# Six slots, three additions and a power: the second half of a windowed-attention block with a mixture of experts

## The chip, the cores and the metric

The program runs on all 8 cores of one Trainium2 chip. Every core computes 256 of the 2048 tokens by itself; no core waits for another. A core has five engines with a queue of instructions each: TensorE (PE; its weight loads are listed as PEld), VectorE (DVE), ScalarE (ACT), GpSimd (POOL) and SyncE (SP), which issues most transfers. The engines meet only through semaphores: an instruction waits until a counter has a value, and adds one to a counter when it is done. The metric is the time in microseconds (us) of the slowest core.

## What is computed

`xn` is the layer norm of the tokens. Two branches start from it, and their results are added to the input.

```python
# branch 1: attention over 38 offsets, then a feed-forward layer
xn1 = ln(xn, ln1_g, ln1_b)
q, k, v = split(xn1 @ qkv_w + qkv_b)                     # 16 heads of 8
scores[d] = (q * shift(k, d)).sum() * 8**-0.5 + pos_bias # d in 0..32, 48, 64, 96, 128, 192
alpha = softmax(scores)                                  # over the offsets
flat = sum(alpha[d] * shift(v, d))
gate = sigmoid(xn1 @ gate_w + gate_b)
x1 = xn + (flat * gate) @ out_w + out_b
h2 = ln(x1, ln2_g, ln2_b)                                # (x1 - mean) * rsqrt(var + 1e-5) * g + b
y1 = x1 + gelu(h2 @ fc1_w + fc1_b) @ fc2_w + fc2_b

# branch 2: 8 experts, the best 2 per token
w = top2(softmax(xn @ router_weight.T + router_bias))
g, u = split(xn @ gate_up_proj[e] + gate_up_bias[e])
act = (clip(u, -7, 7) + 1) * min(g, 7) * sigmoid(1.702 * min(g, 7))
y2 = sum(w[e] * (act @ down_proj[e] + down_bias[e]))

out = x + y1 + y2
```

## The kernel before, in words

A core holds its 256 tokens as two tiles of 128 and a halo of 256 tokens ahead of them. There is no loop over data; every engine's order of work is written out by hand, and the stages overlap because each engine takes another's work in between.

The attention is done in two parts. The *near* part (offsets 0 to 32) is made of products on PE over blocks of 32 tokens; it ends in `near_values`, four blocks, whose sum lies in PSUM (`O_NEAR`), each after a transpose of the weights on DVE (`near_transpose`). The *far* part (48, 64, 96, 128, 192) is elementwise: for each tile `prod` holds five slots, one per offset, of 16 heads with 8 products and a ninth column. `far_scores(t)` on POOL multiplies queries and shifted keys; `far_score_sum(t)` on DVE adds them up to scores; the maximum is joined with the near part's, which PE brings into token order (`maxima_to_tokens`, from `nmax_m` of POOL); ScalarE takes the exponentials, which go into the ninth column; `far_values` multiplies the slots by shifted values, some on DVE and some on POOL. Then near and far are added, and `o` is the sum divided by its ninth column.

`o` is transposed on PE and gated (`mix_t`); the output projection (`attn`) gives the residual `x1`; its mean and variance (`stats2`) give the root `rs` and the normed `z2`; PE transposes it, DVE and ScalarE scale one half each (`h2_t`); `fc1`, called the first product, GELU on ScalarE, and `fc2`, the second product, follow.

Between these steps the experts are served. For each expert `e`: `experts_in(e)` on PE (two products), `up_out` and `glu_out` on ScalarE, `clip(e)` of the one on POOL or DVE, `times_gate(e)` on DVE (the gate: both multiplied), `times_weight(e)` on POOL (the multiply by the router's weight) and `experts_out(e)` on PE, which adds all eight into one bank. The second product stands behind the last of them in PE's queue, and the output is the sum of that bank, the second product and `base`.

## Time and profile before

| What | Value |
|---|---|
| Times of the runs shown | 46.15, 46.64, 47.77 us; median 46.64 |
| Profiled execution | 46.09 us |
| Its span, slowest core (core 4) | 44.2 us; the eight cores 43.7 to 44.2 |
| Busy: PE / DVE / ACT / POOL | 36.7 / 32.5 / 28.4 / 23.0 us |
| Chain that ended last, by engine | DVE 40%, PE 21%, ACT 14%, issue 8%, DMA 7%, POOL 4% |
| Granted PE clock | full over the whole span |

The span runs from a core's first to its last instruction; the time of an execution is 1.9 us longer. Busy times overlap between engines, so the chain says more than they do: it goes back from the last instruction, at each step to what released it. An operation's row has its start, its length, the engine, the line of the kernel, and what it writes and reads. Operations on one engine overlap by some 0.08 us where nothing holds the second one.

### The profile page before, as it was taken

The numbers are of one execution on the slowest core, as the hardware profiler recorded it, in microseconds if no ns is written. First come the engines' busy times: TensorE is split into PE (matmuls) and PEld (weight loads), VectorE is DVE, ScalarE is ACT, GpSimd is POOL, SyncE is SP. The second block draws the span as 40 slices with busy tenths as digits, with TensorE's granted clock in tenths as the row PEclk, the third lists the DMA queues.
The fourth block names the chain that finished last, engine by engine and source line by source line (L and its number), as shares of the span: only waits on it lengthen the run. The fifth ranks groups of instructions, "written<-read, shape, count | busy, mean of one in ns | idle before, by whom it ended". The sixth has DMA issues, their size and how long they took to land.

```text
span 44.2 us, 1055 instructions; the slowest of 8 cores (43.7 to 44.2 us)
## 1 busy us (share of the span) xinstructions
PE 36.7 (83%) x370; PEld 26.3 (60%) x370; DVE 32.5 (74%) x88; ACT 28.4 (64%) x67; POOL 23.0 (52%) x43
## 2 busy tenths in 40 slices
PE   0999589999996999499999959979988828999800
PEld 0323046788884868099698449837953224889600
DVE  2003995799979799999689699999999998304310
ACT  0940339799599579999930999993991864690000
POOL 5700429975008899899997440007799266500000
PEclk9999999999999999999999999999999999999999
DMA  0399279898829996698314995740000000000021
GB/s 0 55 331 242 52 214 242 161 188 239 348 101 209 260 250 117 145 278 209 125 51 159 282 297 161 104 145 30 9 0 0 0 0 0 7 15 0 0 70 49
DMA packets 3622, 5.69 MB, mean 129 GB/s; under 512 B 528, under 2 KB 2592, under 8 KB 3616
## 3 DMA queue, kind: packets, MB, share of 16 engines
q1 hardware_dynamic: 3328, 5.42, 48.4%
q10 hardware_dynamic: 288, 0.20, 1.5%
q8 instruction: 3, 0.05, 0.7%
q14 instruction: 3, 0.02, 0.3%
HBM read 4.55 MB, written 0.14 MB: 106 GB/s over the span
## 4 chain that ended last, share of the span: by engine, by line
DVE 40%; PE 21%; ACT 14%; issue 8%; DMA 7%; POOL 4%; POOLq 0%; DVEq 0%
DMA xo<-in_x_own 7%; PE ps L937 4%; PE ps L946 4%; ACT vbd L432 4%; ACT prob L411 4%; DVE th L588 3%; DVE prod L650 3%; PE ps L836 3%; DVE kvf L551 2%; ACT prob L402 2%; DVE kbd L545 2%; PE ps L744 2%; DVE z L706 2%; DVE sfar L631 2%; PE ps L823 2%
## 5 line engine op out<-in xcount | busy, mean ns | idle before, releaser
L312 POOL TENSOR_TENSOR act_w<-th,w_rep 128x256 f32<-128x256 f32 x8 | 6.2, 786 | 6.6 <-DVE th L588 6.6
L823 PE MATMUL ps<-xn_t,gu 128*128 128x256 f32 x32 | 8.0, 389 | 0.0
L823 PEld LDWEIGHTS ps<-xn_t,gu 128*128 128x128 f32 x32 | 5.7, 189 | 0.7
L731 PE MATMUL ps<-warm 128*128 128x512 bf16 x12 | 4.5, 536 | 1.2 <-DVE warm L491 1.2
L836 PE MATMUL ps<-act_w,down_sb 128*128 128x256 f32 x16 | 4.7, 399 | 0.3 <-POOL act_w L312 0.2
L787 PE MATMUL ps<-kbd,qm 128*128 128x256 f32 x16 | 3.9, 388 | 0.4 <-ACT ps L357 0.4
L588 DVE SCALAR_TENSOR_TENSOR th<-th,up 128x256 f32<-128x256 f32 x8 | 4.1, 546 | 0.1
L424 ACT ACTIVATE up<-ps,up_bias 128x256 f32<-128x256 f32 x8 | 3.7, 482 | 0.8 <-PE ps L823 0.8
L418 ACT ACTIVATE th<-ps,wa 128x256 f32<-128x256 f32 x8 | 3.7, 494 | 0.0
L836 PEld LDWEIGHTS ps<-act_w,down_sb 128*128 128x128 f32 x16 | 2.7, 189 | 1.7 <-POOL act_w L312 1.5
L731 PEld LDWEIGHTS ps<-warm 128*128 128x128 bf16 x12 | 1.5, 132 | 3.4 <-issue 1.6
L787 PEld LDWEIGHTS ps<-kbd,qm 128*128 128x128 f32 x16 | 2.9, 189 | 1.0 <-ACT qm L386 0.6
L298 POOL TENSOR_TENSOR prod<-q_tok,kvf 128x640 f32<-128x640 f32 x2 | 3.1, 1550 | 0.2 <-DMA kvf<-kvf 0.2
L573 DVE STREAM_TRANSPOSE prob_t<-prob 128x512 f32<-128x512 f32 x4 | 2.8, 694 | 0.4 <-ACT prob L411 0.4
L874 PE MATMUL ps<-vbd,prob_t 128*32 128x36 f32 x128 | 2.3, 200 | 0.7 <-ACT vbd L432 0.7
L874 PEld LDWEIGHTS ps<-vbd,prob_t 128*32 128x32 f32 x128 | 2.0, 112 | 1.3 <-ACT vbd L432 1.0
L562 DVE TENSOR_REDUCE nmax<-ps 128x8 f32<-128x512 f32 x4 | 2.7, 669 | 0.0
L503 DVE BATCH_NORM_STATS2 stats<-xo 128x6 f32<-128x128 f32 x2 | 0.5, 286 | 2.9 <-DMA xo<-in_x_own 2.9
L402 ACT ACTIVATE prob<-prob 128x512 f32<-128x512 f32 x3 | 1.9, 631 | 0.8 <-DVE prob L567 0.7
L473 ACT ACTIVATE hid<-ps,wa 128x256 f32<-128x256 f32 x4 | 1.8, 473 | 0.8 <-PE ps L937 0.8
L357 ACT COPY ps<-ca 128x512 f32<-128x512 f32 x4 | 2.2, 594 | 0.0
L330 POOL TENSOR_SCALAR up<-up 128x256 f32<-128x256 f32 x2 | 2.1, 1066 | 0.2
(137 smaller groups left out, 84.3 us busy)
## 6 DMA issues: line engine op xcount, KB each, us to landing
gu<-in_gate_up SPq DMA_DIRECT2D x2, 512.0 KB, 9.0
w_rep<-w_rows SPq DMA_DIRECT2D x2, 512.0 KB, 5.9
kvf<-kvf SPq DMA_DIRECT2D x3, 192.0 KB, 3.0
down_sb<-in_down SPq DMA_DIRECT2D x1, 512.0 KB, 7.0
fc_sb<-in_fc SPq DMA_DIRECT2D x2, 256.0 KB, 6.6
ca<-in_first_consts SPq DMA_DIRECT2D x1, 256.0 KB, 6.0
wa<-in_w_first SPq DMA_DIRECT2D x1, 211.0 KB, 3.5
cl<-in_late_consts SPq DMA_DIRECT2D x1, 196.0 KB, 6.9
```

The source lines that it names most:

```text
L298: P.tensor_tensor(heads_prod[:, t], q_tok[:, t, :].rearrange("p (h d) -> p h d", d=HD).unsqueeze(1).to_broadcast([128, NFAR, HEADS, HD]), ...
L312: P.tensor_tensor(act_w[:, e, :], th[:, e, :], w_rep[:, e, :], ALU.mult).then_inc(S["act_done"], 1)
L402: A.activation(prob[:, b, :], prob[:, b, :], ACT.Exp).then_inc(S["near_exp"], 1)
L418: A.activation(th[:, e, :], bank(B_GU[e % len(B_GU)], 0, OWN), ACT.Gelu_apprx_sigmoid, bias=col(C_GU + 2 * e)).then_inc(S["th_done"], 1)
L424: A.activation(up[:, e, :], bank(B_GU[e % len(B_GU)], OWN, 2 * OWN), ACT.Identity, bias=up_bias[:, e:e + 1]).then_inc(S["u_done"], 1)
L573: V.transpose(prob_t[:, SC_BLOCKS * b:SC_BLOCKS * b + SC_BLOCKS].rearrange("p s g w -> p (s g w)"), prob[:, b, :]).then_inc(S["probt_done" ...
L588: V.scalar_tensor_tensor(out=th[:, e, :], in0=th[:, e, :], scalar=TOP, in1=up[:, e, :], op0=ALU.min, op1=ALU.mult).then_inc(S["gu_act"], 1)
L731: last = E.matmul(bank(b), warm[:, 0:128], warm[:], start=True, stop=True, skip_group_check=True)
L787: last = E.matmul(sc[b][:, i].rearrange("p g w -> p (g w)"), qm[:, s].rearrange("p j r -> p (j r)"), kbd[:, :, BLOCK * s:BLOCK * s + WINDO ...
L823: last = E.matmul(bank(B_GU[e % len(B_GU)], OWN * half, OWN * half + OWN), gu[:, e, INNER * half:INNER * half + INNER], xn_t[:], start=Tru ...
L836: return E.matmul(bank(B_ACC, 0, OWN), down_sb[:, e, :], act_w[:, e, :], start=False, stop=(e == EXPERTS - 1), skip_group_check=True)
L874: last = E.matmul(O_NEAR[32 * g:32 * g + 32, t, VB * hg:VB * hg + VB], prob_t[:, s, hg, BLOCK * half:BLOCK * half + BLOCK], vbd[:, s + hal ...
```

## The change

Seven things are changed; what is computed stays the same.

- `prod` has six slots per tile instead of five. The near part is written into the sixth, and three additions over both tiles at once (slots 0 to 2 with 3 to 5, then 1 and 2 into 0) replace a reduction on DVE, two additions, and five products on PE (`far_sum`).
- POOL multiplies the far values of slots 2 to 4 of tile 0 and no longer 3 and 4; its second `far_scores` stands ahead of `nmax_m`.
- POOL clips experts 0 to 3 instead of 0 and 1.
- On DVE, the fourth `near_transpose` moves behind the exponents' shift. On PE, `near_values(3)` moves behind `experts_in(3)`, `maxima_to_tokens` comes before it, and `experts_in(7)` moves behind the output projection.
- The residual stands on DVE behind the third gate, not the fifth.
- The root is a power on POOL (exponent -0.5) instead of ScalarE's square root and DVE's reciprocal, and it stands in POOL's queue behind the multiply of expert 1.
- `experts_out` of 4 to 7 stands behind the first product; before, 6 and 7.

```diff
-POOL_CLIPS = 2
+POOL_CLIPS = 4
...
-        prod = sb("prod", [128, OWN_TILES, NFAR, HEADS, HD + 1])
-        heads_prod = prod[:, :, :, :, 0:HD]
+        prod = sb("prod", [128, OWN_TILES, NFAR + 1, HEADS, HN])
+        heads_prod = prod[:, :, 0:NFAR, :, 0:HD]
...
# POOL
+                P.memset(root[:], -0.5).then_inc(S["root_exp"], 1)
...
-                def far_values():
+                def far_values(t, f):
                     pool.wait_ge(S["far_exp"], 1)
-                    P.tensor_tensor(heads_prod[:, 0, 3:5],
+                    P.tensor_tensor(heads_prod[:, t, f:NFAR],
...
                 far_scores(0)
+                far_scores(1)
                 pool.wait_ge(S["near_max"], SC_BANKS)
                 P.tensor_tensor(nmax_m[:].rearrange("p s g j -> p (s g) j"),
...
-                far_scores(1)
-
-                for e in range(POOL_CLIPS):
...
-                pool.wait_ge(S["sfar_done"], 1)
-                far_values()
-                for e in range(EXPERTS):
+                clip(0)
+                far_values(0, 2)
+                for e in range(1, POOL_CLIPS):
+                    clip(e)
+                times_weight(0)
+                times_weight(1)
+                pool.wait_ge(S["root_exp"], 1)
+                pool.wait_ge(S["stats2"], 1)
+                link(P.tensor_scalar(var2[:], mv[:, 0:OWN_TILES, 1], EPS, None, ALU.add))
+                P.tensor_tensor(rs[:, 0, 0:OWN_TILES], var2[:], root[:], ALU.pow).then_inc(S["rs2_done"], 1)
+                for e in range(2, EXPERTS):
                     times_weight(e)
# ACT
-                A.activation(scratch[:, 3:4], warm[:, 0:1], ACT.Sqrt)
-
-                act.wait_ge(S["stats2"], 1)
-                A.activation(sd[:, 0, 0:OWN_TILES], mv[:, 0:OWN_TILES, 1], ACT.Sqrt, bias=EPS
-                             ).then_inc(S["sd2_done"], 1)
                 A.activation(scratch[:, 2:3], warm[:, 0:1], ACT.Gelu)
# DVE
                 far_score_sum(0)
-                near_transpose(3)
                 far_score_sum(1)
...
                 V.tensor_tensor(expo[:, :, NFAR, :], nall[:], N_TOK, ALU.subtract).then_inc(S["expo_sh"], 1)
-                clip(2)
+                near_transpose(3)
                 dve.wait_ge(S["far_exp"], 1)
...
-                far_values(0, 3)
                 far_values(1, NFAR)
+                far_values(0, 2)
...
-                V.tensor_tensor(o_sum[:], O_NEAR.rearrange("p t (h n) -> p t h n", n=HN),
+                V.tensor_tensor(prod[:, :, NFAR], O_NEAR.rearrange("p t (h n) -> p t h n", n=HN),
...
-                V.tensor_reduce(ofar[:], prod[:, 1].rearrange("p f h n -> p h n f"), AX.X, ALU.add).then_inc(S["ofar_done"], 1)
...
-                V.tensor_tensor(o_sum[:, 0], o_sum[:, 0], FAR_SUM.rearrange("p (h n) -> p h n", n=HN), ALU.add
-                                ).then_inc(S["o_add"], 1)
-                dve.wait_ge(S["ofar_done"], 1)
-                V.tensor_tensor(o_sum[:, 1], o_sum[:, 1], ofar[:], ALU.add).then_inc(S["o_add"], 1)
-                clip(3)
...
+                dve.wait_ge(S["far_pv"], OWN_TILES)
+                dve.wait_ge(S["far_pv_pool"], 1)
+                V.tensor_tensor(prod[:, :, 0:3], prod[:, :, 0:3], prod[:, :, 3:6], ALU.add).then_inc(S["o_add"], 1)
+                for i in (1, 2):
+                    dve.wait_ge(S["o_add"], i)
+                    V.tensor_tensor(prod[:, :, 0], prod[:, :, 0], prod[:, :, i], ALU.add).then_inc(S["o_add"], 1)
...
-                clip(4)
                 times_gate(2)
-                times_gate(3)
-                times_gate(4)
                 dve.wait_ge(S["xnb_done"], 1)
                 dve.wait_ge(S["attn_ps"], 1)
...
                 last.then_inc(S["stats2"], 1)
-                clip(5)
-                clip(6)
-                dve.wait_ge(S["sd2_done"], 1)
-                V.reciprocal(rs[:, 0, 0:OWN_TILES], sd[:, 0, 0:OWN_TILES]).then_inc(S["rs2_done"], 1)
-                times_gate(5)
+                times_gate(3)
+                clip(4)
+                dve.wait_ge(S["stats2"], 1)
                 dve.wait_ge(S["rs2_done"], 1)
...
-                times_gate(6)
+                times_gate(4)
                 dve.wait_ge(S["z2_tr"], 1)
...
+                clip(5)
+                times_gate(5)
+                clip(6)
+                times_gate(6)
                 clip(7)
                 times_gate(7)
# PE
                 near_values(2)
-                near_values(3)
                 maxima_to_tokens()
                 experts_in(3)
+                near_values(3)
                 experts_in(4)
                 open_sum()
-                far_sum()
...
                 last.then_inc(S["o_tr"], 1)
-                experts_in(7)
...
                 last.then_inc(S["attn_ps"], 1)
+                experts_in(7)
                 E.matmul(bank(B_ACC, 0, OWN), outw[:], mix_t[:], start=False, stop=False, skip_group_check=True)
-                for e in range(5):
+                for e in range(3):
                     experts_out(e)
...
-                experts_out(5)
+                experts_out(3)
...
-                for e in range(6, EXPERTS):
+                for e in range(4, EXPERTS):
                     last = experts_out(e)
```

How POOL's queue moves, from the second score product to the end. `prod<-q_tok,kvf` is a score product, `up<-up` a clip, `prod<-prod,kvf` the value product, `act_w<-th,w_rep` the multiply of one expert. Before:

```order
L298 TENSOR_TENSOR prod<-q_tok,kvf 128x80x8 [waits far_shift,far_ev,qtok_done]
L322 TENSOR_TENSOR nmax_m<-nmax,wa 128x128 [waits near_max]
L298 TENSOR_TENSOR prod<-q_tok,kvf 128x80x8 [waits far_shift,far_ev,qtok_done]
L330 TENSOR_SCALAR up<-up 128x256 [waits u_done] x2
L304 TENSOR_TENSOR prod<-prod,kvf 128x32x8 [waits far_exp,sfar_done]
L312 TENSOR_TENSOR act_w<-th,w_rep 128x256 [waits wrep_in0,gu_act] x4
L312 TENSOR_TENSOR act_w<-th,w_rep 128x256 [waits wrep_in1,gu_act] x4
```

All eight multiplies stand in one piece there, behind everything else. In the changed kernel, over the same stretch:

```order
L298 TENSOR_TENSOR prod<-q_tok,kvf 128x80x8 [waits far_shift,far_ev,qtok_done] x2
L324 TENSOR_TENSOR nmax_m<-nmax,wa 128x128 [waits near_max]
L331 TENSOR_SCALAR up<-up 128x256 [waits u_done]
L305 TENSOR_TENSOR prod<-prod,kvf 128x48x8 [waits far_exp]
L331 TENSOR_SCALAR up<-up 128x256 [waits u_done] x3
L313 TENSOR_TENSOR act_w<-th,w_rep 128x256 [waits wrep_in0,gu_act] x2
L342 TENSOR_SCALAR var<-mv 128x2 [waits stats2,root_exp]
L343 TENSOR_TENSOR rs<-var,root 128x2 [waits pool_chain]
L313 TENSOR_TENSOR act_w<-th,w_rep 128x256 [waits wrep_in0,gu_act] x2
L313 TENSOR_TENSOR act_w<-th,w_rep 128x256 [waits wrep_in1,gu_act] x4
```

The two rows of the root now stand between the multiplies of experts 1 and 2, and the instruction that waits for `stats2` has six multiplies behind it.

How DVE's queue moves from the gating of the attention (`mix_t`) on. `th<-th,up` is a gate, `up<-up` a clip, `x<-ps,xn_b` the residual, `z<-x,mv,rs` a normalised half, `h_t` the scaled half. Before:

```order
L682 SCALAR_TENSOR_TENSOR mix_t<-ps,wa,gate_t 128x256 [waits o_tr,gate_done]
L578 TENSOR_SCALAR up<-up 128x256 [waits u_done]
L588 SCALAR_TENSOR_TENSOR th<-th,up 128x256 [waits u_clip,th_done] x3
L690 TENSOR_TENSOR x<-ps,xn_b 128x256 [waits attn_ps,xnb_done]
...
L578 TENSOR_SCALAR up<-up 128x256 [waits u_done] x2
L702 RECIPROCAL rs<-sd 128x2 [waits sd2_done]
L588 SCALAR_TENSOR_TENSOR th<-th,up 128x256 [waits u_clip,th_done]
L706 TENSOR_SCALAR z<-x,mv,rs 128x128 [waits rs2_done]
```

Three gates and a clip stand ahead of the residual here. In the changed kernel, from the same place to the last gate:

```order
L684 SCALAR_TENSOR_TENSOR mix_t<-ps,wa,gate_t 128x256 [waits o_tr,gate_done]
L593 SCALAR_TENSOR_TENSOR th<-th,up 128x256 [waits u_clip_pool,th_done]
L689 TENSOR_TENSOR x<-ps,xn_b 128x256 [waits attn_ps,xnb_done]
...
L593 SCALAR_TENSOR_TENSOR th<-th,up 128x256 [waits u_clip_pool,th_done]
L583 TENSOR_SCALAR up<-up 128x256 [waits u_done]
L703 TENSOR_SCALAR z<-x,mv,rs 128x128 [waits rs2_done,stats2]
...
L593 SCALAR_TENSOR_TENSOR th<-th,up 128x256 [waits u_clip,th_done]
L707 TENSOR_SCALAR h_t<-ps,wa 128x128 [waits z2_tr]
```

One gate is left ahead of the residual; behind the scaled half, clip and gate of experts 5, 6 and 7 follow, which the diff shows.

## Rows read from the trace of the kernel before

**Rows 1.** Chain of waits, core 4: start us, length us, engine, tile, line.

```profile
22.25 0.91 DVE sfar L631
...
25.33 1.30 DVE prod L650
...
35.14 1.01 DVE z L706 x2
...
37.23 1.96 PE ps L937 x8
39.20 0.86 PE ps L836 x4
40.06 1.80 PE ps L946 x16
```

**Rows 2.** Timeline, POOL, 19 to 26 us: start, length, engine, line, operation.

```profile
19.83 0.41 POOL L322 TENSOR_TENSOR nmax_m<-nmax,wa 128x128 f32<-128x128 f32 x1
20.19 1.54 POOL L298 TENSOR_TENSOR prod<-q_tok,kvf 128x640 f32<-128x640 f32 x1
...
24.97 0.98 POOL L304 TENSOR_TENSOR prod<-prod,kvf 128x256 f32<-128x256 f32 x1 [0.93 <-ACT prod L455]
```

**Rows 3.** Timeline, DVE, 23 to 29 us.

```profile
23.65 0.19 DVE L642 TENSOR_TENSOR nall<-ps,nfar 128x32 f32<-128x32 f32 x1
...
24.86 0.56 DVE L650 TENSOR_TENSOR prod<-prod,kvf 128x384 f32<-128x384 f32 x1 [0.35 <-ACT prod L455]
...
26.55 0.44 DVE L659 TENSOR_TENSOR o_sum<-ps,expo 128x288 f32<-128x288 f32 x1
...
28.44 0.31 DVE L669 TENSOR_TENSOR o_sum<-o_sum,ofar 128x144 f32<-128x144 f32 x1
...
28.86 0.35 DVE L672 RECIPROCAL linv<-o_sum 128x32 f32<-128x32 f32 x1
```

**Rows 4.** Timeline: projection, residual, lone output, root, and a small operation.

```profile
30.86 0.71 PE L920 MATMUL ps<-outw,mix_t 128*128 128x128 f32 x4
...
33.13 0.41 DVE L690 TENSOR_TENSOR x<-ps,xn_b 128x256 f32<-128x256 f32 x1
...
33.84 0.70 PE L836 MATMUL ps<-act_w,down_sb 128*128 128x256 f32 x2 [0.17 <-POOL act_w L312]
...
34.38 0.20 ACT L465 ACTIVATE sd<-mv 128x2 f32<-128x2 f32 x1 [0.99 <-DVE mv L697]
...
4.80 0.24 POOL L245 TENSOR_SCALAR q_scale<-wa 128x4 f32<-128x4 f32 x1 [2.87 <-DMA wa<-in_w_first]
```

**Rows 5.** Timeline, DVE and POOL, 29 to 39 us: instructions that overlap.

```profile
29.66 0.42 DVE L588 SCALAR_TENSOR_TENSOR th<-th,up 128x256 f32<-128x256 f32 x1
30.15 1.57 POOL L312 TENSOR_TENSOR act_w<-th,w_rep 128x256 f32<-128x256 f32 x2 [4.20 <-DVE th L588]
31.06 0.94 DVE L588 SCALAR_TENSOR_TENSOR th<-th,up 128x256 f32<-128x256 f32 x1
...
35.30 0.76 POOL L312 TENSOR_TENSOR act_w<-th,w_rep 128x256 f32<-128x256 f32 x1 [0.82 <-DVE th L588]
35.40 0.74 DVE L706 TENSOR_SCALAR z<-x,mv,rs 128x128 f32<-128x128 f32 x1
...
38.04 0.73 POOL L312 TENSOR_TENSOR act_w<-th,w_rep 128x256 f32<-128x256 f32 x1 [0.76 <-DVE th L588]
```

**Rows 6.** Timeline, DVE and POOL, 15 to 16 us.

```profile
14.96 0.21 POOL L282 TENSOR_TENSOR rank<-equal 128x16 f32<-128x16 f32 x1
15.13 0.73 POOL L286 TENSOR_TENSOR base<-xt_sb,xn_t 128x256 f32<-128x256 f32 x1
15.21 0.69 DVE L614 SCALAR_TENSOR_TENSOR rank<-rank,logit 128x16 f32<-128x16 f32 x1 [0.27 <-POOL rank L282]
```

**Rows 7.** Timeline, core 0: a clip on POOL and an addition on DVE.

```profile
22.67 1.06 POOL L330 TENSOR_SCALAR up<-up 128x256 f32<-128x256 f32 x1
23.45 0.33 DVE L643 TENSOR_TENSOR expo<-sfar,nall 128x160 f32<-128x160 f32 x1
```

More of the change, by code:

```diff
@@ L100, in build @@
         gate_bias = sb("gate_bias", [128, 1])
+        var2 = sb("var2", [128, OWN_TILES])
+        root = sb("root", [128, OWN_TILES])
         stats = sb("stats", [128, TILES, 6])
@@ L325, in _, with clip @@
                                 ).then_inc(S["nmask_done"], 1)
-                far_scores(1)
-                for e in range(POOL_CLIPS):
+                def clip(e):
                     pool.wait_ge(S["u_done"], e + 1)
@@ L454, in _ @@
                 act.wait_ge(S["expo_sh"], 1)
[L455 removed]
+                A.activation(prod[:, :, 0:NFAR, :, HD], expo[:, :, 0:NFAR, :], ACT.Exp).then_inc(S["far_exp"], 1)
                 A.activation(expo[:, :, NFAR, :], expo[:, :, NFAR, :], ACT.Exp).then_inc(S["expo_done"], 1)
@@ L653, in far_values @@
                                     ).then_inc(S["far_pv"], 1)
-                far_values(0, 3)
                 far_values(1, NFAR)
+                far_values(0, 2)
                 dve.wait_ge(S["expo_done"], 1)
                 dve.wait_ge(S["o_ps"], 1)
-                V.tensor_tensor(o_sum[:], O_NEAR.rearrange("p t (h n) -> p t h n", n=HN),
+                V.tensor_tensor(prod[:, :, NFAR], O_NEAR.rearrange("p t (h n) -> p t h n", n=HN),
                                 expo[:, :, NFAR, :].unsqueeze(3).to_broadcast([128, OWN_TILES, HEADS, HN]), ALU.mult
                                 ).then_inc(S["near_part"], 1)
-                dve.wait_ge(S["far_pv"], 2)
-                V.tensor_reduce(ofar[:], prod[:, 1].rearrange("p f h n -> p h n f"), AX.X, ALU.add).then_inc(S["ofar_done"], 1)
                 dve.wait_ge(S["near_part"], 1)
-                dve.wait_ge(S["far_sum_ps"], 1)
-                V.tensor_tensor(o_sum[:, 0], o_sum[:, 0], FAR_SUM.rearrange("p (h n) -> p h n", n=HN), ALU.add
-                                ).then_inc(S["o_add"], 1)
-                dve.wait_ge(S["ofar_done"], 1)
-                V.tensor_tensor(o_sum[:, 1], o_sum[:, 1], ofar[:], ALU.add).then_inc(S["o_add"], 1)
-                clip(3)
-                dve.wait_ge(S["o_add"], 2)
-                V.reciprocal(linv[:], o_sum[:, :, :, HD]).then_inc(S["linv_done"], 1)
+                dve.wait_ge(S["far_pv"], OWN_TILES)
[4 more added lines that the diff above has]
+                    V.tensor_tensor(prod[:, :, 0], prod[:, :, 0], prod[:, :, i], ALU.add).then_inc(S["o_add"], 1)
+                dve.wait_ge(S["o_add"], 3)
+                V.reciprocal(linv[:], prod[:, :, 0, :, HD]).then_inc(S["linv_done"], 1)
                 dve.wait_ge(S["linv_done"], 1)
                 for t in (1, 0):
-                    V.tensor_tensor(o[:, t, :].rearrange("p (h d) -> p h d", d=HD), o_sum[:, t, :, 0:HD],
+                    V.tensor_tensor(o[:, t, :].rearrange("p (h d) -> p h d", d=HD), heads_prod[:, t, 0],
                                     linv[:, t, :].unsqueeze(2).to_broadcast([128, HEADS, HD]), ALU.mult
@@ L837, in experts_out @@
                                     stop=(e == EXPERTS - 1), skip_group_check=True)
-                def far_sum():
-                    pe.wait_ge(S["expo_sh"], 1)
-                    pe.wait_ge(S["far_pv"], 1)
-                    pe.wait_ge(S["far_pv_pool"], 1)
-                    for f in range(NFAR):
-                        last = E.matmul(FAR_SUM, ident, prod[:, 0, f].rearrange("p h n -> p (h n)"), start=(f == 0),
-                                        stop=(f == NFAR - 1), skip_group_check=True)
-                    last.then_inc(S["far_sum_ps"], 1)
                 def weights_to_rows():
@@ L922, in _ @@
                 last.then_inc(S["attn_ps"], 1)
+                experts_in(7)
                 E.matmul(bank(B_ACC, 0, OWN), outw[:], mix_t[:], start=False, stop=False, skip_group_check=True)
-                for e in range(5):
+                for e in range(3):
                     experts_out(e)
+                pe.wait_ge(S["u_done"], 5)
+                pe.wait_ge(S["th_done"], 5)
                 pe.wait_ge(S["z2_done"], OWN_TILES)
```

18 lines of the change are left out of this document (6 added, 12 removed).

## The prediction

> **What bounds the kernel now.** I read the chain of waits first, because it says which engine's work ended last in each stage; then the timelines of GpSimd (POOL) and VectorE (DVE) from 19 us on, where the change acts; then single instructions of those two that overlap; and one pair on another core. All times are us from the span's start, on the profiled core.
>
> The chain shows three stages. From 22 to 29 us DVE finishes the far part of the attention: score sums, value products, sums, normalisation [rows 1, 3]. From 30 to 36 the chain runs through DVE alone: the second norm's mean and variance are there when the root begins at 34.38, its last normalised half (L706) at 36.15 [rows 1, 4]. From 37.23 TensorE (PE) bounds: eight passes of the first product (1.96), two experts' outputs (0.86), sixteen passes of the second product (1.80) [rows 1].
>
> One more thing must be seen, since the new order depends on it: **DVE and POOL take turns.** A gate on DVE (two SBUF operands, 256 elements) takes 0.42 alone. The one that starts at 31.06, while POOL multiplies, takes 0.94 and ends at 32.00, 0.28 after the pair of multiplies ends at 31.72 [rows 5]. The second half of L706 starts at 35.40, during the multiply of 35.30 to 36.06, and ends at 36.14, 0.08 after it [rows 5]. It holds the other way: POOL's value product at 24.97, started during DVE's first one, ends 0.53 after that [rows 2, 3]. And who comes behind in POOL's own queue beats the engine that waits for POOL's result: L282 ends at 15.17, its reader on DVE starts at 15.21, but POOL's next instruction (15.13) has the turn, and a 16-element instruction lasts 0.69 [rows 6].
>
> **Step 1, scores.** POOL's second score product stands directly behind the first, where L322 was: it starts at 19.83 and not 20.19, and ends at 21.37 [rows 2]. DVE's second score sum no longer stands behind the fourth transpose; it runs from 21.40 for 0.9 instead of from 22.25 [rows 1, 3]. L322 (0.41) now ends at about 21.75, and PE reads it after one block of near values, not two, so its maxima come at about 22.75, just when the sum's maximum is ready. So L642 starts at 22.78 against 23.65: **0.87 earlier**. PE's part of that is an estimate; if it comes late, rival D holds. The fourth transpose moves behind the exponents' shift, where DVE waited for ScalarE anyway, and its reader on PE has until 25.8.
>
> **Step 2, far values.** The exponentials end at 23.95. DVE takes tile 1 first (640 elements; by 384 in 0.56 and 144 in 0.31 an element costs 1.04 ns, so 0.82): until 24.80. POOL's three slots (384 elements instead of 256) wait for that. Two cost 0.53 from DVE's end, and 640 elements 1.54 [rows 2], so I take 0.82: until 25.61. DVE's last two slots wait for POOL, until 25.89, against 26.63. Gain left: 0.74.
>
> **Step 3, the sum.** The near part (0.44) ends at 26.25. Gone are the reduction (L663), two additions of 144 and five products on PE. Three additions replace them, each waiting for the last: 864 elements (0.31 + 720 x 1.04 ns = 1.06) and twice 288 (0.46), with 0.03 between: 2.07, until 28.32. The reciprocal starts there against 28.86 [rows 3]. I charge 0.05 for the added waits: **0.48 gained** at the normalised output. The two clips taken from DVE here and POOL's three more clips are free if clips do not take turns: on core 0 DVE's L643 (160 elements, two SBUF operands) starts at 23.45 inside a clip that ends at 23.73 and takes 0.33, which is what its size costs (0.31 + 16 x 1.04 ns) [rows 7]. The Trainium skill (GPSIMD Engine Reference, "Key points") says that GpSimd shares its SBUF interfaces with VectorE and contends with DVE instructions that have two SBUF inputs. It makes no exception for a one-input clip; by that, the clips would hold up the additions, and the time would be that of rival C.
>
> **Step 4, residual.** The output projection starts at 30.38 instead of 30.86 and takes 0.71 [rows 4]; the eighth expert's products stand behind it now. DVE has one gate before the residual, not a clip and three gates. That gate waits out POOL's first multiply and ends at 30.8, so L690 waits for PE only: 31.11 against 33.13. From its start to the statistics' use is 1.25 [rows 4], 1.22 to their end: 32.33. **2.0 gained.**
>
> **Step 5, root.** Away go ScalarE's root, one table load and DVE's reciprocal. POOL, idle by then, does 0.08 of wake-up (a gate's end to the multiply that waits for it, 30.08 to 30.15 [rows 5]), a small addition (0.24, as L245 [rows 4]), a link of 0.09, and the power. No row shows a power. Below it cannot cost less than POOL's 16-element product, 0.21 [rows 6]; above, I bound it by POOL's costliest elementwise instruction here, 1.54 for 640 elements [rows 2]. With two elements per partition it is nearer to the first: 0.35. The root is there at **T = 33.1** (32.95 to 34.3).
>
> **Step 6, the queue behind the root.** POOL is in order, so multiplies 2 to 7, each 0.73 alone [rows 6], now stand behind the power; before, the gates of five experts came ahead of the residual and only three behind it. By the turns: multiply 2 has the port until T+0.69, as in rows 6; L703's first half until T+0.78; multiply 3 until T+1.38; second half until T+1.46 = 34.56 (against 36.15). Gate 4 ends at T+1.79, multiply 4 runs T+1.87 to T+2.60. PE transposes (0.35), the halves of the activations come at T+2.45, and the first product starts at **T+2.55 = 35.65 instead of 37.23**. Then clip 5, held by multiply 4, and gate 5 end at T+3.27, and multiply 5 at T+4.08. From there the two engines alternate: gate 0.28 after the multiply, 0.08 to POOL, 0.73 of multiply, 1.09 per expert. Multiply 6 ends at T+5.17, multiply 7 at **T+6.26 = 39.36, against 38.77 before** [rows 5].
>
> **Step 7, the end.** PE's first product is over at T+4.51; outputs 4, 5 and 6 follow (0.43 each) and end at about T+5.8. Output 7 waits for multiply 7: 0.04, and 0.70 when it runs alone [rows 4] where a queued one costs 0.43. It ends at T+7.0 = 40.10, against 40.06 [rows 1]. The second product is unchanged. So the 1.6 us gained ahead of the first product is given back by the multiplies: the sum is **+0.04**. Against the profiled execution (46.09 us, of which 44.2 is span) that is 46.1. The runs shown are 46.15, 46.64 and 47.77; their median is 0.55 above the profiled one. I put the forecast on the mean of the three lowest of these four times, 46.29: **46.3 us**.
>
> **Rivals.** A: *the turns cost less than I count.* If multiplies and gates merely overlap, multiply 7 ends near T+4.9, and PE sets the end: transposes from T+1.2, first product T+2.1 to T+3.85, four outputs 1.73, so 1.2 earlier: **45.1**. Against it stand rows 5 and 6; for it, that they show each pair once, not six in a row.
>
> B, on the slow side: *the power is dear.* Everything behind T moves one to one, the multiplies above all, since POOL does nothing else meanwhile. At a power of 1.25 the time is 47.2, from where it counts as slower; at the upper bound of 1.54 it is **47.5**. For it: no row has a power, and a clip on POOL, which compares twice, already costs 1.06 where a multiply of as many elements costs 0.73 [rows 6, 7]. Against it: so few elements.
>
> C: *clips take turns too.* The first addition waits until 26.82, the next for a clip until 28.66, the last until 29.90, so the normalised output comes 1.9 late: **48.2**. Rows 7 speak against it; the page's sentence, taken as it stands, for it.
>
> D: *the far stage gives nothing*, because POOL's three-slot product or PE's maxima come late: 0.48 is lost, **46.8**.
>
> **Chances and range.** A measurement of this kernel can tell about 2% (0.93 us) from no change. Forecast 0.58 (its own range is 45.7 to 46.9, from T and 0.3 of other errors), A 0.15, B 0.12, C 0.05, D 0.10. Faster by over 2%: A and a tail of the forecast, 0.18. Slower: B, C and the other tail, 0.20. Within: 0.62. A range of 45.0 to 47.2 leaves out B, C and little else.
>
> **What would show it.** In the changed profile: L646 starts at about 22.8; L669 takes 1.06; L689 starts near 31.1; L343's length decides B; L703's halves are each held by a multiply; the first product starts near 35.7; PE waits for the last multiply (L313) ahead of output 7. If PE does not wait there, A is right; if L669 and L672 last a microsecond each, C is. What would make all of it wrong is a lower granted clock on PE, which has less to do between 28 and 31 us.

## The result, and the profile after

The changed kernel takes **48.2 us** (median of four executions, 47.99 to 48.57), beside 47.2 of the kernel before on the same chip. The ratio is 1.042 with a 95% interval of 1.035 to 1.050: 4.2% slower. The forecast was 46.3, with a range of 45.0 to 47.2. Times here and below are medians of all executions, while ratios leave out executions that were disturbed, of either kernel; without those the medians of before beside the experiments are 46.5 to 46.65 us. The execution of before that was profiled was a low one: over all executions those medians were 46.97, 46.74, 47.16 and 46.57 us.

| | before | after |
|---|---|---|
| Profiled execution, slowest core's span | 46.09, 44.2 us | 48.57, 45.9 us |
| Busy PE / DVE / ACT / POOL | 36.7 / 32.5 / 28.4 / 23.0 us | 35.8 / 32.6 / 26.7 / 27.1 us |
| Chain by engine | DVE 40%, PE 21%, ACT 14%, issue 8%, POOL 4% | DVE 34%, PE 21%, issue 13%, POOL 13%, ACT 5% |

Cores first. The view of spans by core, changed kernel (span, mean granted clock):

```profile
core 0: 45.9 us, clock 1.000
core 1: 44.7 us, clock 1.000
core 2: 45.9 us, clock 1.000
...
core 4: 44.5 us, clock 1.000
core 5: 45.4 us, clock 1.000
```

Before, the eight lay between 43.7 and 44.2. So there are two questions: why the good cores became slower, and why the cores now differ by 1.4 us. A third is why the time is 2.6 us longer than the longest span, where before it is 1.9. The first input lands at 3.5 to 4.9 us, differently on each core and in each execution. So I compare cores by the time **from the first statistics, which wait for it, to the end of the last addition** (`y_t`), called the *run-through* below. Before it is 38.1 to 38.2 us on six cores, and 38.4 and 38.5 on cores 6 and 2. After, it is 39.0 on cores 1, 3, 4 and 7, and 39.5, 39.6, 39.7 and 40.2 on cores 6, 5, 0 and 2.

Chain of waits, changed kernel, core 2 (the slowest; start, length, what):

```profile
21.71 0.25 PE ps L865 x8
21.97 1.01 issue
22.97 0.55 PE ps L865 x19
...
23.81 0.20 DVE nall L646
...
33.66 0.39 POOL var L342
34.31 0.52 issue
34.82 1.41 POOL act_w L313 x2
36.23 0.46 issue
36.73 0.73 POOL act_w L313
...
41.17 0.70 PE ps L837 x2
41.87 1.80 PE ps L936 x16
```

Two things stand here that the chain of before [rows 1] did not have: a stretch of 1.01 us in the third block of near values (L865) in which PE waits for nothing that the profile shows, and the root on POOL with the multiplies behind it, which now lead up to the last output.

Timeline of POOL and DVE on core 1, one of the good cores, changed kernel (start, length, engine, line, operation; [idle before, releaser]):

```profile
32.40 0.39 POOL L342 TENSOR_SCALAR var<-mv 128x2 f32<-128x2 f32 x1 [1.21 <-DVE mv L696]
32.87 0.72 POOL L343 TENSOR_TENSOR rs<-var,root 128x2 f32<-128x2 f32 x1
33.56 1.41 POOL L313 TENSOR_TENSOR act_w<-th,w_rep 128x256 f32<-128x256 f32 x2
...
22.54 0.19 DVE L646 TENSOR_TENSOR nall<-ps,nfar 128x32 f32<-128x32 f32 x1
...
26.04 1.06 DVE L669 TENSOR_TENSOR prod<-prod 128x864 f32<-128x864 f32 x1
27.13 1.02 DVE L672 TENSOR_TENSOR prod<-prod 128x288 f32<-128x288 f32 x2
...
31.01 0.42 DVE L689 TENSOR_TENSOR x<-ps,xn_b 128x256 f32<-128x256 f32 x1 [0.41 <-PE ps L907]
...
33.70 1.35 DVE L703 TENSOR_SCALAR z<-x,mv,rs 128x128 f32<-128x128 f32 x2 [0.95 <-POOL rs L343]
```

The reader should see that the far stage and the residual came as forecast (L646 at 22.54, L669 1.06 long, L689 at 31.01), and that the root did not. The statistics end at 32.24, and the power ends at 33.59: **1.35 us**, where the sum had 0.76. Before, the same distance was 0.56. The power on two elements per partition takes 0.72, as long as a multiply of 256 elements, and the addition 0.39 where the row of a like one had 0.24 [rows 4].

### The profile page after: what moved, and what is told of

The parts are those of the page before. It is cut to its first block, busy times and chain, and to the rows that moved or that the text cites. A ratio compares the mean times of both kernels' runs of the same rounds, so it can differ in the third digit from the quotient of the medians.

```text
span 45.9 us, 1034 instructions; the slowest of 8 cores (44.5 to 45.9 us)
## 1 busy us (share of the span) xinstructions
PE 35.8 (78%) x360; PEld 25.4 (55%) x360; DVE 32.6 (71%) x85; ACT 26.7 (58%) x64; POOL 27.1 (59%) x48
## 3 DMA queue, kind: packets, MB, share of 16 engines
q1 hardware_dynamic: 3328, 5.42, 46.3%
## 4 chain that ended last, share of the span: by engine, by line
DVE 34%; PE 21%; issue 13%; POOL 13%; DMA 7%; ACT 5%; POOLq 2%; DVEq 0%
POOL act_w L313 8%; DMA xo<-in_x_own 7%; PE ps L865 4%; PE ps L824 4%; DVE prod L654 4%; PE ps L936 4%; ACT vbd L442 4%; DVE kvf L556 2%; DVE prod L669 2%; DVE kbd L550 2%; PE ps L745 2%; DVE prod L672 2%; POOLq L186 2%; PE ps L759 2%; DVE qm L542 2%
## 5 line engine op out<-in xcount | busy, mean ns | idle before, releaser
L331 POOL TENSOR_SCALAR up<-up 128x256 f32<-128x256 f32 x4 | 4.6, 1159 | 0.5 <-ACT up L434 0.2
L865 PE MATMUL ps<-vbd,prob_t 128*32 128x36 f32 x128 | 2.8, 200 | 2.1 <-issue 1.0
L865 PEld LDWEIGHTS ps<-vbd,prob_t 128*32 128x32 f32 x128 | 2.3, 112 | 3.2 <-issue 1.4
L305 POOL TENSOR_TENSOR prod<-prod,kvf 128x384 f32<-128x384 f32 x1 | 1.6, 1552 | 2.3 <-ACT prod L465 2.3
```

Source lines behind the costliest of these rows:

```text
L331: P.tensor_scalar(up[:, e, :], up[:, e, :], 1.0 - LIMIT, 1.0 + LIMIT, ALU.max, ALU.min).then_inc(S["u_clip_pool"], 1)
L865: last = E.matmul(O_NEAR[32 * g:32 * g + 32, t, VB * hg:VB * hg + VB], prob_t[:, s, hg, BLOCK * half:BLOCK * half + BLOCK], vbd[:, s + hal ...
```

## The experiments

### The root, undone and doubled

*e1: root back on ScalarE and DVE*, POOL's part left out; with ScalarE's root back, `experts_in(7)` stands ahead of the projection again, so that its work on ScalarE comes ahead of the root. *e2: the same, but POOL's queue still waits for the root ahead of multiply 2.* *e3: the power twice.*

```diff
 # e1, POOL
-                pool.wait_ge(S["stats2"], 1)
-                link(P.tensor_scalar(var2[:], mv[:, 0:OWN_TILES, 1], EPS, None, ALU.add))
-                P.tensor_tensor(rs[...], var2[:], root[:], ALU.pow).then_inc(S["rs2_done"], 1)
 # e1, ACT: Sqrt of the statistics, as before; DVE: reciprocal behind clip(4)
 # e2, POOL, in the place of the lines taken away
+                pool.wait_ge(S["rs2_done"], 1)
 # e3, POOL
+                link(P.tensor_tensor(rs[...], var2[:], root[:], ALU.pow))
                 P.tensor_tensor(rs[...], var2[:], root[:], ALU.pow).then_inc(S["rs2_done"], 1)
```

> The changed kernel, but the root is taken as before: square root on ScalarE, reciprocal on DVE, nothing on POOL, so multiplies 2 to 7 stand behind no root; the eighth expert's products go ahead of the output projection again, since ScalarE could not load its table in time otherwise. Theory (the root on POOL costs 1.35 us from the statistics to the root, where ScalarE and DVE need some 0.85 here, and it also holds six multiplies): on a core without a PE stall the root is there at about 33.1 instead of 33.6, the first product starts near 34.8 instead of 36.2, the last multiply ends near 38.5 instead of 39.8, so the undisturbed cores' span falls from 44.7 to about 43.4; the time falls by about 1.3 us. Rival (the root's place does not matter, since clips, gates and multiplies alone set the tail): the last multiply stays within 0.3 us of 39.8.

> As the kernel with the root on ScalarE and DVE, but POOL waits for the root ahead of multiply 2, so only the place in the queue is kept, not the work. Theory (both the price of the power and the place in the queue count): the end comes some 0.5 us before the changed kernel's and some 0.8 us after that of the kernel without the wait. Rival (only the power's price counts): within 0.2 us of the kernel without the wait.

> The changed kernel with the power taken twice, one after the other. Theory (everything behind the root moves one to one with it): the power's 0.72 and a link of 0.09 come on top on every core, span and time +0.8 us, and multiply 7 still ends 6.25 us after the root. Rival (the tail has slack of its own): less than +0.4 us.

**Measured.** e1: 46.76 us, ratio to before 1.001 (0.994 to 1.008). The root is there 0.77 behind the statistics, the halves end 0.71 behind it, and the run-through of a good core is 37.66: 1.33 shorter than after, 0.45 shorter than before. e2: 49.1, with cores below the full clock in every execution, and no ratio; on its core 3, at full clock, the run-through is 38.5. e3: 49.7, likewise; on cores at full clock the root comes 2.13 behind the statistics, 0.78 later than with one power, and the last multiply 6.24 behind the root, as with one.

Timeline of DVE in e1 (core 1), and of POOL in e3 (core 4):

```profile
33.09 0.60 DVE L705 TENSOR_SCALAR z<-x,mv,rs 128x128 f32<-128x128 f32 x2
```

```profile
33.40 0.72 POOL L343 TENSOR_TENSOR rs<-var,root 128x2 f32<-128x2 f32 x1
34.20 0.69 POOL L344 TENSOR_TENSOR rs<-var,root 128x2 f32<-128x2 f32 x1
```

What follows: the root on POOL costs a good core 1.33 us, in two pieces. Its own instructions are 0.58 (1.35 against 0.77). The rest, 0.75, is its place in the queue: multiplies 2 and 3 wait for it and then fall on the two halves, which take 1.35 instead of 0.60. The second piece was in the forecast, the first only in part. e2 keeps the second piece alone and costs 0.88 more than e1 (38.54 against 37.66), so the split is good to some 0.13. Everything behind moves one to one, as e3 shows. But e1 is no faster than before though its good cores gain 0.45, and e2 and e3 lose far more than their good cores do. So something else decides the slowest core.

### The stall on PE

The 1.01 us are a wait for instructions, as the transfers suggest. Transfers of the changed kernel by queue, core 2 from 20.5 to 21.6 us, and core 1 from 16.7 to 18.5 (packets, MB, share of 16 engines):

```profile
q1 hardware_dynamic: 177, 0.23, 60.8%
q8 instruction: 1, 0.02, 5.5%
```

```profile
q1 hardware_dynamic: 105, 0.39, 83.7%
q8 instruction: 1, 0.02, 5.8%
```

Queue 8 brings one packet of 16 KB, between the weights that SP has issued from 15.7 on (queue 1). On core 1 it lands at 18.4, on core 2 at 21.55. In the traces of the kernels that issue those weights where the change does, 15 of 64 cores have a gap in that block. Each gap ends 1.3 to 1.7 us behind that landing, and where the packet landed by 20.7 there is one only in e4, where the block comes earlier. Before, two cores had it too (0.50 on core 2, 0.41 on core 6); there the sum of the scores and its maximum on DVE ended at 23.1 to 23.6 anyway and hid most of it. In the profile of the change they end at 22.3 to 23.1, and the stall is in the open. DVE's next instruction on core 2 waits for PE:

```profile
23.81 0.19 DVE L646 TENSOR_TENSOR nall<-ps,nfar 128x32 f32<-128x32 f32 x1 [1.28 <-PE ps L852]
```

*e4: the near values and maxima ahead of experts 2 and 3 on PE*, to give the maxima 1 us of slack. *f1: the changed kernel with the down weights (512 KB) and the first product's (256 KB) issued behind the halves of the router weights, at 22.4 and 23.8 instead of 15.7 and 17.1 us.* *f2: f1 and e1 together. f4: before, with f1's move. g3: f1 once more.* Their expectations, in that order:

```diff
 # e4, PE
-                experts_in(2)
                 near_values(2)
                 maxima_to_tokens()
+                experts_in(2)
                 experts_in(3)
 # f1, SP (PE waits for down_in at the first output, no longer in open_sum)
-                sp.dma_start(down_sb[:], down).then_inc(S["down_in"], 16)
...
-                sp.dma_start(fc1_sb[:], fc1).then_inc(S["fc1_in"], 16)
...
                     sp.dma_start(w_rep[:, experts]..., rows).then_inc(S[f"wrep_in{n}"], 16)
+                    if n == 0:
+                        sp.dma_start(down_sb[:], down).then_inc(S["down_in"], 16)
+                sp.dma_start(fc1_sb[:], fc1).then_inc(S["fc1_in"], 16)
```

> The changed kernel, but on PE the third block of near values and the maxima stand ahead of the third expert's products instead of behind them, so that the maxima are ready about half a microsecond before DVE needs them even if PE stalls there for a while. Theory (PE stalls of 0.4 to 1.0 us on some cores, which the kernel before hid behind DVE's later score sum, now lie on the chain and make the slowest core): undisturbed cores stay at 44.5 to 44.8 us of span, the cores with a stall come down to about the same, and the time falls by 0.6 to 1.2 us. Rival (the stalls come from elsewhere and are only seen there): the spans keep their spread of 44.5 to 45.9 and the time stays.

> The changed kernel, with nothing but two transfers moved on SP: the weights of the second expert stage (down, 512 KB) and of the first product (256 KB) are issued behind the router weights' first half and second half instead of ahead of them, at about 22.7 instead of 15.7 and 17.1 us, and PE waits for the former at its first reader. Theory (the stall of 0.4 to 1.0 us inside the third block of near values is PE waiting for its next 16 KB of instructions, whose transfer shares the DMA engines with those weights: in all kernels so far each stall ends 1.4 to 1.7 us after that transfer, and cores on which it lands by 20.8 have none): the instruction transfer lands by about 19.5 on every core, no core has a gap over 0.1 us in that block, and from the landing of the first input to the last addition every core takes 39.0 us, as cores 1, 3, 4 and 7 of the changed kernel did, instead of up to 40.2. The slowest core gains 0.5 to 1.2 us, the time is 47.0 to 47.6, the root's 1.35 us from the statistics stays. Rival (the stall has another cause, and the lateness of the instruction transfer only goes along with it): gaps as before on two to four cores, 48.2 us.

> The same two transfers moved, and the root back on ScalarE and DVE. If root and stall are the two things that failed, both repairs add up: no gaps, first input to last addition 37.7 us on every core against 38.1 to 38.5 in the kernel before, and a time 0.4 to 0.9 us below the kernel before (ratio 0.98 to 0.99). Rival: the root alone was repaired by the earlier run and the stall has another cause; ratio 1.00 as there.

> The kernel before with the same two transfers moved: its share in the gain of the other runs. The stall was hidden there behind DVE's later score sum but for 0.2 to 0.4 us on two cores (first input to last addition 38.4 to 38.5 there, 38.1 to 38.2 elsewhere), so the theory gives 0.0 to 0.4 us: ratio 0.99 to 1.00. Should it gain as much as the changed kernel does, the stall was not more exposed by the change and that part of the explanation falls.

> The changed kernel with the two transfers moved, once more, beside the run with fillers on the same chip: 47.3 to 47.8 us, ratio 1.0175, one or more cores with a mean granted clock of 0.96 in most executions, no gap in the third block of near values.

**Measured.** e4: 48.4 us, 1.041 (1.026 to 1.056): nothing gained in time. Two of its three stalled cores have their maxima in time (gaps of 0.37 and 0.40) and a run-through of 39.3, the third (gap 0.85) has 39.8; the others at full clock have 39.05 to 39.3. So the order does take the smaller stalls off the chain. But 11 of its 32 cores have a mean clock of 0.96, where the change has 4 of 32, so its time does not say what that was worth.

f1: 47.7 us, 1.0175 (1.008 to 1.027), and 47.9, 1.030 (1.022 to 1.038), in a repeat beside the fillers below. In the seven profiles with moved transfers the packet lands between 17.8 and 19.9 us on all 56 profiled cores, and none has a gap. Timeline of PE in the changed kernel (core 2) and in f1 (core 7):

```profile
21.64 0.32 PE L865 MATMUL ps<-vbd,prob_t 128*32 128x36 f32 x8
22.97 0.55 PE L865 MATMUL ps<-vbd,prob_t 128*32 128x36 f32 x23 [1.01 <-issue]
```

```profile
21.81 0.68 PE L865 MATMUL ps<-vbd,prob_t 128*32 128x36 f32 x30
```

f2: 46.35 us, 0.989 (0.984 to 0.993). f4: 46.28 us, 0.989 (0.985 to 0.993), run-through 38.1 on six cores. What follows: moving the transfers takes the stall away, so its cause is settled: the packet of 16 KB, held up by the weights issued ahead of it. What the stall costs in time is not settled. In ratios the move is worth 2.5 points in the changed kernel and 1.2 in the repeat, whose interval overlaps that of the change; 1.2 in e1; and 1.1 before. But in the changed kernel the longest span does not fall: it is 45.6 to 46.3 in the four executions, and 45.5 to 46.1 in the six of f1 and its repeat that enter the ratios, five of them with a core at a clock of 0.96 as the longest. And f4's profile, without a gap, has two cores at 38.4 all the same, as before has, so that its 1.1 points are the stall's is not shown.

f2 and f4 have the same ratio, although f2's good cores are 0.43 us faster (37.65 against 38.08). Its longest span is shorter too: in the executions that enter the ratios its median is 43.95 against 44.4. **What the change without its root gains in the span is lost behind it.** In f4 the time is 1.79 to 1.84 us longer than the longest span, in all 55 executions of before 1.74 to 1.93; in f2 it is 1.88 to 2.52, and in the four of the changed kernel 2.67, 2.39, 2.64 and 1.75. The traces show what comes there: queue 8 brings one more packet of PE's instructions, on core 2 of the changed kernel from 47.72 to 48.81, when its last instruction has ended at 45.95. Transfers of that core from 46 to 49 us:

```profile
core 2 of [0, 1, 2, 3, 4, 5, 6, 7], span 45.9 us
...
q8 instruction: 1, 0.02, 2.3%
```

Seven of the eight cores have such a packet there. In five profiled executions (the change, e4, f1, f2, f3) the time is the landing of the last such packet less 0.24 or 0.25 us; in the other ten it is the longest span and 1.79 to 1.88. So, by that, 0.74 of the 48.57 us of the profiled execution is spent on a packet that lands behind all the work. In the four kernels with before's order on PE (before, f4, g2, h1) the same packet lands inside the span, between 33.6 and 42.0, on all 32 cores; in the eleven others it comes behind the span on 44 of 88. In the change PE has ten products fewer than before (360 against 370); that this is the reason was not tried, and no run moves this packet alone.

Two cores of f2 (1 and 7, run-through 38.2) give 0.55 back at the far scores. POOL's first score product waits there for the transfer that shifts keys and values (`kvf`); on core 5, without such a wait, it starts at 18.05. POOL on core 7:

```profile
18.58 3.06 POOL L298 TENSOR_TENSOR prod<-q_tok,kvf 128x640 f32<-128x640 f32 x2 [0.73 <-DMA kvf<-kvf]
```

### The clock

In f1's profile no core stalls, yet the core with the longest span, core 6, has a mean clock of 0.962: half the clock from 36 to 39.5 us, while PE is busy. The spans and clocks of all executions give a count of cores with a mean clock below 0.99: before 6 of 440 (55 executions), after 4 of 32, f1 and its repeat 10 of 64, e1 2 of 80, e4 11 of 32, e2 and e3 more than a third. These kernels differ in how long PE stands still around the residual and the root. Behind the residual: 0.97 us before, 1.24 in e1, 1.27 after, 1.67 in e2, 2.04 in e3; and after has two more stretches of 0.73 ahead of it, for the normalised output and its gating, where e1 has one and before has one of 0.3.

*g2: before, with one part of the change alone, the root on POOL (behind multiply 4). h1: g2 with three products on zeros on PE behind the outputs of experts 0 to 4, where it waits for the halves. g1: f1 with four such products.*

```diff
 # g2, POOL
-                for e in range(EXPERTS):
+                for e in range(5):
                     times_weight(e)
+                pool.wait_ge(S["stats2"], 1)
+                link(P.tensor_scalar(var2[:], mv[:, 0:OWN_TILES, 1], EPS, None, ALU.add))
+                P.tensor_tensor(rs[...], var2[:], root[:], ALU.pow).then_inc(S["rs2_done"], 1)
+                for e in range(5, EXPERTS):
+                    times_weight(e)
 # h1, PE
+                zeros(3)
                 pe.wait_ge(S["z2_done"], OWN_TILES)
```

> The kernel before with one part of the change alone: the root as a power on GpSimd, behind the multiply of expert 4 in its queue. If the root's price is a matter of its own instructions (wake-up, addition 0.24 to 0.39, link, power 0.72), the root is there 1.35 to 1.45 us behind the statistics instead of 0.56, the normalised halves end about 0.65 later since multiply 5 now starts with them, and everything behind moves with them: first input to last addition 38.8 to 39.0 instead of 38.1 to 38.2, ratio 1.014 to 1.02, more if the longer wait of PE costs it the clock. Rival (the root is only dear in the changed order): 0.1 us or less.

> The kernel before with the root on GpSimd alone, as in the run before, and three products on zeros on PE behind the outputs of experts 0 to 4, where it waits 1.6 us for the normalised halves. Without them three to six cores of eight fall to half the clock behind that wait and end 1.5 to 1.9 us later than the others, in every execution. Theory (the longer standstill of PE costs it the clock): at most one core falls in an execution; first input to last addition 38.8 as on that kernel's undisturbed cores; time 47.0 to 47.6 instead of 48.6, ratio 1.005 to 1.02, so that the root's own 0.6 us is all that is left. Rival (power or GpSimd have to do with the clock in another way): three to six cores at 0.96 again, 48.4 to 48.8 us.

> The changed kernel with the two transfers moved, and four products on zeros added to PE (128x512 into a bank that nothing uses then), where it has nothing to do: one ahead of the wait for the normalised output, one behind its transposes, two between the outputs of experts 1 and 2. Theory (the granted clock falls to half on a core in nearly every execution of the changed kernel, because PE stands still longer behind the residual there): no core shows less than the full clock, and the slowest core loses nothing behind the first product; time 47.2 to 47.4 against 47.7, ratio to the kernel before 1.010 to 1.015. The fillers themselves cost under 0.1 us on the path, since PE waits 0.73, 0.73 and 1.27 us there. Rival (the clock falls for something else): one to three cores at 0.96 as before, the same time as the repeat without fillers.

**Measured.** g2: 48.6 us, 1.048 (1.031 to 1.064), more than the whole change. The root comes 1.40 behind the statistics, the run-through of the cores at full clock is 38.7 to 39.2 (38.78 on core 0); and 16 of 32 cores have a mean clock of 0.96. Timeline of PE in g2, core 0 and core 1:

```profile
36.77 0.44 PE L931 MATMUL ps<-xo,z 128*128 128x128 f32 x2 [1.60 <-DVE z L708]
...
37.81 1.97 PE L939 MATMUL ps<-h_t,fc_sb 128*128 128x256 f32 x8 [0.16 <-issue]
```

```profile
36.94 0.44 PE L931 MATMUL ps<-xo,z 128*128 128x128 f32 x2 [1.59 <-DVE z L708]
...
37.98 3.59 PE L939 MATMUL ps<-h_t,fc_sb 128*128 128x256 f32 x8 [0.16 <-issue]
```

The same eight passes take 1.97 and 3.59 us. Windows of 1 us on core 1 (window, its length, busy time and count of PE, PEld, DVE, ACT, POOL, then the granted clock):

```profile
35.00:36.00 1.00, 0.35 (x2) 0.00 (x0) 0.38 (x2) 0.00 (x0) 0.92 (x3) 1.00 0.00 0
36.00:37.00 1.00, 0.06 (x1) 0.06 (x2) 1.00 (x3) 0.00 (x0) 0.55 (x1) 1.00 0.03 8
...
38.00:39.00 1.00, 1.00 (x3) 0.82 (x4) 0.60 (x2) 0.00 (x0) 0.24 (x2) 0.50 0.00 0
39.00:40.00 1.00, 1.00 (x4) 0.82 (x3) 0.00 (x0) 0.48 (x1) 0.50 (x1) 0.50 0.06 16
40.00:41.00 1.00, 1.00 (x4) 0.82 (x3) 0.00 (x0) 0.56 (x2) 0.00 (x0) 0.50 0.00 0
```

PE does nearly nothing for two windows, then the clock goes to the lower level (1.2 GHz) just as the first product needs it, while PE is busy all the time. Core 0 stood still as long and kept the full clock.

h1: 47.4 us, 1.014 (1.009 to 1.020). One of 72 cores has the lower clock. PE in h1, core 2:

```profile
35.36 0.81 PE L733 MATMUL ps<-warm 128*128 128x512 bf16 x3
37.12 0.44 PE L932 MATMUL ps<-xo,z 128*128 128x128 f32 x2 [0.94 <-DVE z L708]
...
38.15 1.97 PE L940 MATMUL ps<-h_t,fc_sb 128*128 128x256 f32 x8 [0.16 <-issue]
```

g1: 47.9 us, 1.028 (1.009 to 1.046); one core of 32 has the lower clock, but the time does not fall against f1's repeat (47.9). In its profile the slowest core is the one whose first input lands latest, at 4.67.

What follows: three products that nothing needs take 3 points off the root's 4.8%. So of the root's price in the kernel before 1.4% is its own 0.6 us and the rest is the clock that PE loses while it waits for it. In the changed kernel the fall is rarer, and without it (g1 against f1's repeat) the time is the same within what was measured; how much it costs there stays open.

### Two multiplies on DVE

*f3 is f2 with the multiplies of experts 6 and 7 on DVE, behind their gates.* In f2, multiply 7 still ends 5.5 us behind the root, and PE waits for it.

```diff
 # POOL: for e in range(2, 6), DVE:
                 clip(6)
                 times_gate(6)
                 clip(7)
+                weight(6)
                 times_gate(7)
+                weight(7)
```

> As the run with both repairs, and the multiplies of experts 6 and 7 on DVE behind their gates instead of on GpSimd. If it is the turn-taking of multiplies and gates that sets the end (multiply 7 ends 5.5 us behind the root, PE waits 0.4 for it ahead of output 7), the last multiply ends at about 37.9 instead of 38.5, PE runs from the first product to the last output without a wait and ends it 0.5 earlier; first input to last addition 37.1 to 37.2, ratio to the kernel before 0.965 to 0.98. Rival (PE's own work is the bound from the first product on): no change against the run with both repairs.

> The kernel with both repairs and the multiplies of experts 6 and 7 on DVE, once more in five rounds for a narrower interval: 45.6 to 46.1 us, ratio 0.975 to 0.99, no core below the full clock.

**Measured.** 45.96 us, 0.983 (0.972 to 0.994), run-through 37.1 on five cores. In a second batch of five rounds 46.49 us, beside 46.57 of before, and 0.984 (0.978 to 0.990): three of its six executions took 47.1 to 47.5 and do not enter the ratio. In the profiled one of these, core 0 waits 2.29 us ahead of POOL's first score product, for the transfer that held up two cores of f2. DVE and PE in f3, core 0:

```profile
36.65 0.41 DVE L601 TENSOR_TENSOR act_w<-th,w_rep 128x256 f32<-128x256 f32 x1
36.98 0.41 DVE L594 SCALAR_TENSOR_TENSOR th<-th,up 128x256 f32<-128x256 f32 x1
37.43 0.42 DVE L601 TENSOR_TENSOR act_w<-th,w_rep 128x256 f32<-128x256 f32 x1
```

```profile
34.77 1.96 PE L940 MATMUL ps<-h_t,fc_sb 128*128 128x256 f32 x8 [0.16 <-issue]
36.57 2.04 PE L849 MATMUL ps<-act_w,down_sb 128*128 128x256 f32 x8
38.45 1.95 PE L949 MATMUL ps<-hid,fc_sb 128*128 128x128 f32 x16
```

PE now runs from the first product to the end without a wait, and the gates, with no multiply beside them, take 0.41 again. So it was indeed the turns of gates and multiplies that set the end behind the root. By the ratios the version is 1.6 to 1.7% below before; f4, which only moves two transfers of before, is 1.1% below, and the intervals overlap.

## Why the prediction was wrong, step by step

**Steps 1 and 2, scores and far values:** right on half of the cores. L646 starts 18.82 us behind the first landing on core 1, where the forecast's 22.78 is 18.80 behind it. The three-slot product and DVE's last two slots then end 21.64 and 21.92 behind it (forecast 21.63 and 21.91). On cores 0, 2, 5 and 6 L646 came 0.6 to 1.2 late. The step said that PE's part was an estimate, and rival D named PE's maxima; but I looked for a queue behind another, not for a wait for instructions, although two cores of before had it and rows of "issue" stood in the chain's shares.

**Step 3, the sum:** right to 0.1. L669 takes 1.06, L672 0.53 and 0.46. Rival C is out, and that its 48.2 us is the time measured is chance. But the clips do not go free in both directions. POOL's clips of 256 elements take 1.38 (26.64 to 28.02, core 1) where they begin inside DVE's long addition, against 1.06 alone [rows 7]; the addition beside them keeps its 1.06, and the next is held by 0.08. The sentence of the Trainium skill (GPSIMD Engine Reference, "Key points") that the forecast cited, that GpSimd contends with two-input instructions of DVE, holds here in that it is the clip that waits.

**Step 4, residual:** on the good core 27.29 behind the landing, forecast 27.13: 0.16 late.

**Step 5, root: the step that failed.** Forecast 0.76 from the statistics, measured 1.35 on every core. The power was put at 0.35, near POOL's small product (0.21), because it has two elements; it takes 0.72. The addition was put at 0.24 and takes 0.39, where it runs beside DVE's gate and clip. The range of the power, 0.21 to 1.54, held it; the choice inside the range was wrong. Rival B was the right mechanism, but at the measured price it gives 46.9 us, so the root alone is not the whole miss.

**Step 6, the queue behind the root:** right to 0.02. The halves end at T + 1.45 (forecast 1.46), gate 4 at T + 1.79, multiply 7 at T + 6.25 (6.26). Rival A is out; its own sum had taken the first product at 1.75, where rows 1 have 1.96.

**Step 7, the end:** right in its terms, output 7 ending at T + 7.0, as forecast. Taken together, a good core's run-through is 39.0, where the forecast gives 38.2: 0.16 from step 4 and 0.59 from step 5.

**The other half of the miss** is that the sum was made for a core where nothing goes wrong, and the time is that of the slowest of eight. Two terms were put at nothing. The stall costs cores 0, 2 and 5 of the profile 0.6 to 1.2 us. And the 1.9 us from the longest span to the time were taken over as they were, where three of the four executions have 2.4 to 2.7. For the profiled execution that adds up: 46.13 forecast, 0.16 and 0.59 from steps 4 and 5, 1.2 of stall on core 2, 0.2 less since its input landed earlier than in the profile of before, and 0.74 behind the span make 48.6, against 48.57. No core is below the full clock there.

Over the four executions the longest span has a median of 45.8 us, and that of before beside the experiments 44.65 to 44.9. That is about 1 us more, much as the 0.9 that the good cores lose; and their loss is the root's, since with the root back (e1) they are 1.33 faster. Some 0.6 comes on behind the span. The last sentence of the prediction named a lower clock between 28 and 31 us as what would upset it, and gave it no chance; in two of the four executions the core with the longest span has a clock of 0.963, and where a trace shows the fall (f1, core 6) it comes at 36 us. And the forecast started from the lowest executions of before, 0.2 to 0.35 us under the medians of 46.5 to 46.65.

## What to carry to other kernels

A step that is moved onto a slower engine costs its own duration on the path, and can cost more in what another engine loses by waiting: with the root alone moved, 1.4 points were its own and some 3 were PE's clock. So count the longest standstill of PE ahead of dense products before and after a change, and try filling it; it paid in h1 and not in g1. Where the slowest of eight cores is the metric, read the other cores too, and set the time beside the longest span: a gain of 0.45 us in the span went unseen here in 0.3 us behind it. An instruction of two elements on GpSimd may cost as much as one of 256; measure the one that no row shows before building an order on it.

## What the runs showed of the hardware that was not expected

- A power on GpSimd over 128x2 elements takes 0.69 to 0.74 us, the second in a row about as much as the first.
- PE's instructions come in packets of 16 KB over the DMA engines that also carry the data. One that lands late stops PE for 0.1 to 1.0 us, until 1.3 to 1.7 us behind its landing; 768 KB of weights issued 7 us later put an end to it on 56 of 56 cores.
- In five profiled executions a packet of PE's instructions landed 2.1 to 2.9 us behind the last instruction of its core, and the time is that landing less 0.24 or 0.25 us.
- The granted clock fell to half behind a standstill of 1.6 us on 16 of 32 cores, and on 1 of 72 with 0.81 us of products on zeros in it. Why one core falls and its neighbour, whose rows are the same to 0.2 us, does not, no run here shows.
- The first input lands between 3.5 and 4.9 us, another time on each core and in each execution; with eight cores and the slowest as the metric this alone moves the time by some tenths of a microsecond.
